# Last stage of a fused attention and mixture-of-experts layer: tiles of 1024 tokens instead of 512, and the residual added between statistics and bias

**Trace summary.** How to read it: one execution, slowest core, us unless ns; L and a number is a source line. 1 busy time by engine, 2 the same in 40 slices (tenths; PEclk the granted TensorE clock), 3 DMA queues, 4 the chain that set the end, 5 groups by cost and what they waited for, 6 DMA issues and landing times. The chain is left out here.

```text
span 2168.8 us, 41948 instructions
## 1 busy us (share of the span) xinstructions
PE 1756.5 (81%) x12055; PEld 1110.0 (51%) x12055; DVE 1355.9 (63%) x2850; ACT 1122.2 (52%) x1954; POOL 866.2 (40%) x1107
## 2 busy tenths in 40 slices
PE   2678888898998998898898897105999999999950
PEld 1333344444444444444444443105999989999940
DVE  5577878888888888888788883253333333333328
ACT  1155466565655656655565664034555555555535
POOL 3001111324323332442432234613666666666648
PEclk9588799999989989989998996557999999999975
DMA  5446535455445454635545441057444444444438
GB/s 166 119 114 190 177 104 157 105 143 157 106 128 140 122 138 113 167 95 141 157 108 148 108 110 50 21 190 232 65 65 66 67 63 67 63 68 63 67 71 271
DMA packets 170786, 254.97 MB, mean 118 GB/s; under 512 B 44832, under 2 KB 108448, under 8 KB 170528
## 3 DMA queue, kind: packets, MB, share of 16 engines
q1 hardware_dynamic: 108208, 144.41, 25.8%
q0 software_dynamic: 45424, 87.85, 18.6%
q10 hardware_dynamic: 17024, 20.97, 3.0%
HBM read 138.98 MB, written 114.16 MB: 117 GB/s over the span
## 5 line engine op out<-in xcount | busy, mean ns | idle before, releaser
L774 ACT ACTIVATE a_probs<-stp 128x512 f32<-128x512 f32 x1024 | 573.4, 598 | 510.1 <-PE stp L682 504.9
L954 DVE TENSOR_REDUCE a_mx<-sm 128x1 f32<-128x512 f32 x1024 | 680.1, 682 | 212.1 <-PE sm L674 209.6
L674 PE MATMUL sm<-k_st,q_st 48*128 48x512 f32 x1024 | 472.0, 514 | 117.7 <-DVE a_mx L954 81.4
L682 PE MATMUL stp<-q_st,k_st 50*128 50x512 f32 x1024 | 461.4, 514 | 26.4 <-DMA q_st<-mt_d 23.9
L674 PEld LDWEIGHTS sm<-k_st,q_st 48*128 48x128 f32 x1024 | 188.4, 204 | 487.6 <-DVE a_mx L954 302.2
L1361 DVE SCALAR_TENSOR_TENSOR e_h<-ps_u,u_scale,e_sg 128x512 f32<-128x512 f32 x144 | 108.1, 751 | 332.1 <-PE ps_u L1272 332.1
L652 PE MATMUL cacc<-a_probs,v_aug 128*32 128x512 f32 x2048 | 310.8, 682 | 1.3 <-ACT a_probs L774 1.2
L1234 POOL DMA_INDIRECT sum_d<-e_yw,e_pair x144 | 230.3, 1599 | 200.2 <-ACT e_yw L1337 168.8
L682 PEld LDWEIGHTS stp<-q_st,k_st 50*128 50x128 f32 x1024 | 184.0, 202 | 44.4 <-issue 19.9
L1223 POOL DMA_INDIRECT e_xg<-xn_d,e_pair x144 | 142.1, 987 | 97.0 <-DMA e_pair<-table_d 53.4
L465 POOL TENSOR_SCALAR a_rs<-a_st 128x4 f32<-128x4 f32 x48 | 11.0, 229 | 425.3 <-DVE a_st L791 425.3
(11 more groups left out here) (210 smaller groups left out, 3155.0 us busy)
## 6 DMA issues: line engine op xcount, KB each, us to landing
qk_d<-a_qk_hi SPq DMA_DIRECT2D x256, 128.0 KB, 2.4
q_st<-qk_d SPq DMA_DIRECT2D x128, 192.0 KB, 3.5
k_st<-qk_d SPq DMA_DIRECT2D x128, 192.0 KB, 4.3
qk_d<-a_qk_lo SPq DMA_DIRECT2D x128, 128.0 KB, 3.9
y_d<-a_y POOLq DMA_DIRECT2D x16, 512.0 KB, 4.8
a_xp<-in_L_attn_hidden_states POOLq DMA_DIRECT2D x16, 512.0 KB, 7.9
a_yp<-y_d POOLq DMA_DIRECT2D x16, 512.0 KB, 8.9
sum_d<-zeros SPq DMA_DIRECT2D x16, 512.0 KB, 3.9
```

What stands on the lines that cost most here:

```text
L674: te.matmul(sm[r % 2][:], q_st[at:at + KR, ga, slot, t * P:(t + 1) * P], k_st[at:at + KR, ga, slot, :], start=True, stop=True).then_inc(sm ...
L682: te.matmul(stp[r % 2][:], k_st[at:at + KM, g, r // 2, j * P:(j + 1) * P], q_st[at:at + KM, g, r // 2, :], start=True, stop=True).then_inc ...
L774: sc.activation(probs[:, j % 2, r, :], stp[r % 2][:], ACT.Exp, scale=HD ** -0.5).then_inc(exp_done, 1)
L954: ve.reduce_max(mx[:, ga % 2, row:row + 1], sm[r % 2][:], AX_X).then_inc(max_done[r % 2], 1)
```

**Old kernel.**

| | before |
|---|---|
| median of runs | 2176.2 us |
| the profiled execution's own time | 2170.3 us |
| its span | 2168.8 us |
| first statistics of the last stage | at 2107.24 us |
| last sum of the last stage begins, and lasts | at 2163.47 us, 1.77 us |
| bn_stats, 64 in all | 22.3 us busy |
| bn_aggr, 64 in all | 5.7 us busy |
| last stage, 2120 to 2140 us: VectorE, GpSimd, ScalarE busy | 19.50, 18.91, 11.74 us of 20 |
| the same stretch: DMA share, rate | 1.00, 322 GB/s |

**Task.**

```python
x = x + _layernorm(_L0_attn_ref(_layernorm(x, axis=-1), ...), axis=-1)
x = x + _layernorm(_L0_ffn_ref(_layernorm(x, axis=-1), router_kernel_DE, kernel_gating_EDF,
                               kernel_up_EDF, kernel_down_EFD), axis=-1)   # <- this residual and norm

def _layernorm(x, axis=-1, eps=1e-05):
    m = jnp.mean(x, axis=axis, keepdims=True)
    v = jnp.var(x, axis=axis, keepdims=True)
    return (x - m) / jnp.sqrt(v + eps)
```

**Change tried.** The tiles are now 4, then seven times 8, then 4 blocks of 128 tokens: nine tiles instead of 16, with three buffers instead of four. The sum is written back into `s`, so `o` is gone, and ScalarE waits for the store of tile i-3 before it writes `s` again. The constant -0.5 has eight columns and is set by GpSimd at the start of the stage. VectorE's order is now stats(i), total(i-1), shifts(i), so the bias belongs to the tile whose statistics were just taken, with its GpSimd step in between; GpSimd's order is rstd_of(i), total(i-1). VectorE still adds the first half of each tile and GpSimd the second.

```diff
-    N, D = T // 512, 4
-    HALVES = (slice(0, 2), slice(2, 4))
+    SIZES = [4] + [8] * (T // P // 8 - 1) + [4]
+    STARTS = [sum(SIZES[:i]) for i in range(len(SIZES))]
+    N, D = len(SIZES), 3
...
-        acc, s, o = (sb(n, [P, D, 4, 256]) for n in ("acc", "s", "o"))
+        acc, s = (sb(n, [P, D, 8, 256]) for n in ("acc", "s"))
...
+                def total(i):
+                    n = SIZES[i]
+                    pool.wait_ge(normed, STARTS[i] + n)
+                    pool.wait_ge(R["x2_ahead_in"], 16 * ahead(T))
+                    own = s[:, i % D, POOL_FROM * n // 8:n]
+                    nc.gpsimd.tensor_tensor(own, own, ahead_rows(i, POOL_FROM * n // 8, n), ALU.add).then_inc(summed_pool, 1)
...
                 for i in range(N):
                     rstd_of(i)
-                    if i >= 2:
-                        total(pool, nc.gpsimd, i - 2, 1)
+                    if i >= 1:
+                        total(i - 1)
...
+                def total(i):
+                    n = POOL_FROM * SIZES[i] // 8
+                    dve.wait_ge(normed, STARTS[i] + n)
+                    dve.wait_ge(R["x2_ahead_in"], 16 * ahead(T))
+                    own = s[:, i % D, 0:n]
+                    nc.vector.tensor_tensor(own, own, ahead_rows(i, 0, n), ALU.add).then_inc(summed_dve, 1)
 
                 for i in range(N):
                     stats(i)
                     if i >= 1:
-                        shifts(i - 1)
-                    if i >= 2:
-                        total(dve, nc.vector, i - 2, 0)
-                shifts(N - 1)
-                for i in range(max(N - 2, 0), N):
-                    total(dve, nc.vector, i, 0)
+                        total(i - 1)
+                    shifts(i)
+                total(N - 1)
...
                 for i in range(N):
                     act.wait_ge(shift, i + 1)
                     if i >= D:
-                        act.wait_ge(summed[0], i - D + 1)
-                        act.wait_ge(summed[1], i - D + 1)
-                    for t in range(4):
+                        stored_all(act, i - D)
+                    for t in range(SIZES[i]):
                         nc.scalar.activation(s[:, i % D, t, :], acc[:, i % D, t, :], ACT.Identity,
                                              bias=nb[:, i % D, t:t + 1], scale=rs[:, i % D, t:t + 1]).then_inc(normed, 1)
-                    if i >= 2:
-                        store(i - 2)
+                    if i >= 1:
+                        store(i - 1)
```

More of the change, by code:

```diff
@@ L1373, in _ @@
                 steps(dve, body)
+POOL_FROM = 4
 def ahead(T):
@@ L1391, in sem, with rows, ahead_rows, stored_all @@
             return ctx.enter_context(nc.semaphore("f_" + name))
-        acc, s, o = (sb(n, [P, D, 4, 256]) for n in ("acc", "s", "o"))
-        raw, st, rs = sb("raw", [P, D, 4, 6]), sb("st", [P, D, 4, 2]), sb("rs", [P, D, 4])
-        nb = sb("nb", [P, D, 4])
+        acc, s = (sb(n, [P, D, 8, 256]) for n in ("acc", "s"))
+        raw, st, rs = sb("raw", [P, D, 8, 6]), sb("st", [P, D, 8, 2]), sb("rs", [P, D, 8])
+        nb, mh = sb("nb", [P, D, 8]), sb("mh", [P, 8])
         acc_in, out_done = [sem(f"acc_in{k}") for k in range(D)], [sem(f"out_done{k}") for k in range(D)]
         bn, agg, rstd, shift = sem("bn"), sem("agg"), sem("rstd"), sem("shift")
[L1398 to L1410, removed]
+        normed, mh_ready = sem("normed"), sem("mh_ready")
+        summed_dve, summed_pool = sem("summed_dve"), sem("summed_pool")
+        def rows(dram, at, n):
+            return dram[at * P:(at + n) * P, :].rearrange("(t p) h -> p t h", p=P)
+        def ahead_rows(i, lo, hi):
+            at = STARTS[i] + lo
+            return R["x2_ahead"][:].rearrange("p n t h -> p (n t) h")[:, at:at + hi - lo, :]
+        def stored_all(eng, i):
+            eng.wait_ge(out_done[i % D], 16 * (i // D + 1))
         with nc.Block() as block:
@@ L1416, in _ @@
                     if i >= D:
-                        sp.wait_ge(normed, 4 * (i - D + 1))
-                    sp.dma_start(acc[:, i % D], rows(sum_d, i)).then_inc(acc_in[i % D], 16)
+                        sp.wait_ge(normed, STARTS[i - D] + SIZES[i - D])
+                    sp.dma_start(acc[:, i % D, 0:SIZES[i]], rows(sum_d, STARTS[i], SIZES[i])).then_inc(acc_in[i % D], 16)
             @block.gpsimd
@@ L1422, in rstd_of @@
                 def rstd_of(i):
-                    r_ = rs[:, i % D, :]
-                    pool.wait_ge(agg, 4 * (i + 1))
+                    n = SIZES[i]
+                    r_ = rs[:, i % D, 0:n]
+                    pool.wait_ge(agg, STARTS[i] + n)
                     if i >= D:
-                        pool.wait_ge(normed, 4 * (i - D + 1))
-                    nc.gpsimd.tensor_scalar(r_, st[:, i % D, :, 1], R["y_scale2"][:], EPS, ALU.mult, ALU.add).then_inc(rstd, 1)
+                        pool.wait_ge(normed, STARTS[i - D] + SIZES[i - D])
+                    nc.gpsimd.tensor_scalar(r_, st[:, i % D, 0:n, 1], R["y_scale2"][:], EPS, ALU.mult, ALU.add).then_inc(rstd, 1)
                     pool.wait_ge(rstd, 3 * i + 1)
-                    nc.gpsimd.tensor_tensor(r_, r_, R["neg_half"][:], ALU.pow).then_inc(rstd, 1)
+                    nc.gpsimd.tensor_tensor(r_, r_, mh[:, 0:n], ALU.pow).then_inc(rstd, 1)
                     pool.wait_ge(rstd, 3 * i + 2)
                     nc.gpsimd.tensor_scalar(r_, r_, R["y_scale"][:], None, ALU.mult).then_inc(rstd, 1)
+                def total(i):
+                    n = SIZES[i]
+                    pool.wait_ge(normed, STARTS[i] + n)
+                    pool.wait_ge(R["x2_ahead_in"], 16 * ahead(T))
+                    own = s[:, i % D, POOL_FROM * n // 8:n]
+                    nc.gpsimd.tensor_tensor(own, own, ahead_rows(i, POOL_FROM * n // 8, n), ALU.add).then_inc(summed_pool, 1)
+                nc.gpsimd.memset(mh[:], -0.5).then_inc(mh_ready, 1)
+                pool.wait_ge(mh_ready, 1)
                 for i in range(N):
                     rstd_of(i)
-                    if i >= 2:
-                        total(pool, nc.gpsimd, i - 2, 1)
-                for i in range(max(N - 2, 0), N):
-                    total(pool, nc.gpsimd, i, 1)
+                    if i >= 1:
+                        total(i - 1)
+                total(N - 1)
             @block.vector
@@ L1445, in stats @@
                         dve.wait_ge(shift, i - D + 1)
-                    for t in range(4):
+                    for t in range(SIZES[i]):
                         nc.vector.bn_stats(raw[:, i % D, t, :], acc[:, i % D, t, :]).then_inc(bn, 1)
-                    for t in range(4):
-                        dve.wait_ge(bn, 4 * i + t + 1)
+                    for t in range(SIZES[i]):
+                        dve.wait_ge(bn, STARTS[i] + t + 1)
                         nc.vector.bn_aggr(st[:, i % D, t, :], raw[:, i % D, t, :]).then_inc(agg, 1)
                 def shifts(i):
+                    n = SIZES[i]
                     dve.wait_ge(rstd, 3 * (i + 1))
                     if i >= D:
-                        dve.wait_ge(normed, 4 * (i - D + 1))
-                    nc.vector.scalar_tensor_tensor(out=nb[:, i % D, :], in0=st[:, i % D, :, 0], scalar=-1.0, in1=rs[:, i % D, :],
+                        dve.wait_ge(normed, STARTS[i - D] + SIZES[i - D])
+                    nc.vector.scalar_tensor_tensor(out=nb[:, i % D, 0:n], in0=st[:, i % D, 0:n, 0], scalar=-1.0, in1=rs[:, i % D, 0:n],
                                                    op0=ALU.mult, op1=ALU.mult).then_inc(shift, 1)
+                def total(i):
[4 more added lines that the diff above has]
+                    nc.vector.tensor_tensor(own, own, ahead_rows(i, 0, n), ALU.add).then_inc(summed_dve, 1)
                 for i in range(N):
@@ L1472, in store @@
                 def store(i):
-                    act.wait_ge(summed[0], i + 1)
-                    act.wait_ge(summed[1], i + 1)
-                    act.dma_start(rows(out, i), o[:, i % D]).then_inc(out_done[i % D], 16)
+                    act.wait_ge(summed_dve, i + 1)
+                    act.wait_ge(summed_pool, i + 1)
+                    act.dma_start(rows(out, STARTS[i], SIZES[i]), s[:, i % D, 0:SIZES[i]]).then_inc(out_done[i % D], 16)
                 for i in range(N):
@@ L1479, in _ @@
                     if i >= D:
-                        act.wait_ge(summed[0], i - D + 1)
-                        act.wait_ge(summed[1], i - D + 1)
-                    for t in range(4):
+                        stored_all(act, i - D)
+                    for t in range(SIZES[i]):
                         nc.scalar.activation(s[:, i % D, t, :], acc[:, i % D, t, :], ACT.Identity,
                                              bias=nb[:, i % D, t:t + 1], scale=rs[:, i % D, t:t + 1]).then_inc(normed, 1)
-                    if i >= 2:
-                        store(i - 2)
-                for i in range(max(N - 2, 0), N):
-                    store(i)
+                    if i >= 1:
```

(2 more changed lines are left out.)

**After the run.** Change in run time: +0.69%.

The changed kernel takes 2197.24 us (median of 15 runs, 2188.2 to 2201.81) against 2179.74 us for the kernel before on the same chips (median of 15, 2171.23 to 2194.5). The two medians lie 17.5 us apart. The ratio worked out over all the runs is 1.0069, with a 95% interval from 1.0052 to 1.0086: about 15 us, or 0.7%, slower, with 11 to 19 us inside the interval.

The account below looks back on a forecast made before the run. The last stage was taken as bound by VectorE and GpSimd together, 7.0 us per 1024 tokens. Six longer periods (9 to 14 us) plus last tiles (5 or 6) were given as 14.5 to 20.5 us: 2193 us, range 2180 to 2200.

Parts of the forecast that it names:

- The pipeline becomes a chain: Last stage: shifts(i) waits for rstd_of(i) of the same iteration, so a large tile takes 8.5 to 9.3 us against 7.0.
- The links: One large tile: statistics 3.2 us, VectorE's sum with multiply-add 1.4, power 1.1 to 1.9, last multiply 0.35, GpSimd's sum with bias 2.4.
- upper bound for the power: GpSimd's power on eight columns: 1.9 us if it grows by column, 1.1 if its 1.04 us is fixed.
- the six periods: Steady part of the last stage: six large-tile periods together cost 9 to 14 us.
- The bias behind the wide sum: GpSimd's 1024-wide sum, 2.37 us, begins some 0.07 us ahead of VectorE's bias; together 2.4 us per tile.
- The ends of the stage: Last tiles: a short tile's bias waits behind a wide sum and 1.5 MB is stored at the end, adding 5 or 6 us.
- The way to the other side: Bias slips in ahead of GpSimd's sum, costs 0.16 us; period falls to about 6.5 us, time would be 2171 us.
- Loads, stores and buffers: Last stage's loads and stores move the same bytes; 8.5 us per tile asks less of the DMA than before.
- The total: Stage 14.5 to 20.5 us longer; kernel 2193 us, about 0.8% more, range 2180 to 2200 us.

**Why the prediction was right, and where its sum was not.**

**The main cause.** The change is slower because VectorE's bias of a tile now needs GpSimd's factors of the same tile, so VectorE sits idle for 2.33 us in each large tile. A tile of 1024 tokens takes 8.90 us instead of 2 x 3.50, and the last stage 77.6 us instead of 61.6. VectorE's time for 1024 tokens, in us from the start of each step to the start of the next, shows where the 1.90 us come from:

| VectorE, us per 1024 tokens | before | after |
|---|---|---|
| statistics | 2 x 1.77 | 3.16 |
| sum | 2 x 0.60 | 1.19 |
| idle until the factors are there | 0 | 2.33 |
| bias, held by GpSimd's sum | 2 x 1.13 | 2.22 |
| together | 7.00 | 8.90 |

The idle time adds 2.33 us and the larger tiles give back 0.4. The hold behind GpSimd's sum costs the same per token before and after, so it is a part of the 8.90 us but not of the growth. With VectorE and GpSimd back in the old order on the large tiles, the stage took 65.1 us and the kernel 1.0019 times the time before (interval 1.0 to 1.0038); with the new order put on the old tiles of 512 tokens, the stage took 86.8 us and the kernel 1.0124 times (1.0088 to 1.0161). There the idle time in front of the bias was 1.69 us, the bias took its old 1.21 us, and a tile took 5.07 us instead of 3.50. The four stages make a small table:

| last stage, us | old order | new order |
|---|---|---|
| tiles of 512, four buffers, own tile for the sum | 61.6 | 86.8 |
| mostly tiles of 1024, three buffers, sum in place | 65.1 | 77.6 |

In both rows the new order costs time, 25.2 and 12.5 us. The wide tiles gain 9.2 us under the new order, where they halve the number of trips through the chain, and lose 3.5 us under the old one. That loss lies at the ends of the stage: cut at the same tokens, the middle took 40.6 us against 42.0 before, but the first 1536 tokens took 1.0 us more and the stretch from the last large tile's bias to the end of the span 4.0 us more. Over that whole stage VectorE waits 15.4 us for loads after the first, and in the kernel before only 0.5 us. Whether the tile size or the three buffers bring these costs at the ends was not separated.

**The pipeline becomes a chain.** The prediction said that the bias of a tile would wait for GpSimd's factors of its own iteration and that the period would be a sum of links. This held. The links, as forecast and as the trace of the changed kernel has them from start to start: statistics 3.2 and 3.16 us; VectorE's sum with GpSimd's multiply-add behind it 1.4 and 1.41; the power 1.1 to 1.9 and 1.77 (of which 1.67 is the instruction); the last multiply 0.35 and 0.27; GpSimd's sum with the bias behind it 2.4 and 2.29. The forecast's upper bound for the power, called growth by column, leaves a fixed part without saying so, as twice 1.04 us would be 2.1; the measured value fell between its bounds. Together 8.5 to 9.3 were forecast and 8.90 us measured. Over the six periods that is 11.4 us more than the kernel before takes for the same tokens (53.4 against 12 x 3.50 = 42.0), inside the forecast 9 to 14.

**The bias behind the wide sum.** The prediction said that GpSimd's sum, the next instruction behind the factors, would again begin 0.07 us ahead of the bias and hold it for its whole length. In the trace the sum starts at 2153.60 us and the bias at 2153.67 us, and both end within 0.02 us of each other. That this is a hold and not a wait for something else was shown on the changed kernel by one added wait, which lets GpSimd's sum begin only after the bias: the bias fell from 2.29 to 0.17 us, the period from 8.90 to 6.77 us, and the stage from 77.6 to 65.1 us. The Trainium skill, in "SBUF — State Buffer", section "Who interferes with whom", has the rule: a VectorE instruction with two SBUF inputs and a GpSimd instruction that reads SBUF exclude each other for the whole instruction, and "Issue order, not op shape, decides who blocks." The traces agree on both counts: the bias, which reads the mean and the factor from SBUF, takes 2.29 us when it comes second and 0.17 us when it comes first, and GpSimd's multiply-add takes 1.15 us behind VectorE's sum and, on the same eight columns with only VectorE's statistics beside it, 0.28 us. The statistics, with one input tile, took 2.71 us beside GpSimd's sum and 2.70 us without it.

**The ends of the stage, where the sum was off.** The prediction put 5 or 6 us at the last tiles, from a last bias held by a wide sum and from 1.5 MB to be stored at the end. What lies outside the six periods came near to that in size, 16.0 - 11.4 = 4.6 us, but by luck, as its place was another. The last bias took 0.16 us: GpSimd's sum of the tile before still had to wait for ScalarE's eight activations and started 0.6 us later than the bias, so it could not hold it. From the end of the last wide bias to the end of the span the changed kernel took 13.05 us, and the kernel before 11.01 us from the same token on, so the end cost 2.0 us. Of these, 1.3 us lie behind the last sum, which is followed by 4.9 us instead of 3.6. So the term for the last tiles was too large by 3 to 4 us. The other 2.7 us are at the start, for which the prediction had no term: the first 1536 tokens took 11.19 us to the end of their last bias (2118.09 to 2129.28 us) instead of 8.53 us (2107.24 to 2115.77), since the chain is there from the first tile on.

**The way to the other side.** The prediction said that with the bias ahead of GpSimd's sum the period would fall to about 6.5 us and the time to 2171 us. The changed kernel with that order forced had a period of 6.77 us, but took 2184.02 us beside 2180.4 us for the kernel before, 1.0029 times as long (1.0001 to 1.0058). The price was mis-sized in the prediction itself: six periods shorter by 0.5 us give 3 us, not 5, and the ends are left out. In the trace the middle of this stage took 1.4 us less than before, and the two ends 1.6 and 3.4 us more.

**Loads, stores and buffers.** The prediction said that the same bytes at a slower pace would ask less of the DMA. The DMA share, 1.00 between 2120 and 2140 us of the kernel before, was 0.67 and 0.71 in two stretches of the steady part after, and with four buffers instead of three the period stayed at 8.90 us and the kernel at 1.0079 times the time before (1.0047 to 1.011), no better than with three.

**The total.** 2193 us was forecast, in a range from 2180 to 2200; 2197.24 us was measured beside 2179.74 us for the kernel before. The kernel before itself moved by 3.5 us between the first runs and these. The stage grew by 16.0 us, inside the forecast 14.5 to 20.5. That forecast is a slip of half a microsecond above its own terms: 9 to 14 and 5 to 6 us make 14 to 20.

**What to carry to other kernels.**

Before reordering one engine's stream, ask for each instruction when its inputs are made: a small one moved from "one tile ago" to "this tile" brings the other engine's latency into the stream, here 2.33 us of idle time per tile. Then look at which instruction of the other engine is released at the same moment; where the two exclude each other, the order of release decides whether 0.17 us of work takes 0.17 or 2.29. Wider tiles do not shorten such a hold per token (1.21 us on 512 tokens, 2.29 us on 1024), and they shorten a chain only as far as its links have fixed parts: under the new order 1024 tokens took 8.90 us in one tile and 10.14 us in two. The ends of the stage count too: with wide tiles and the hold taken out, the middle of the stage was 1.4 us shorter than before and the ends together 5.0 us longer.

**What the runs showed of the hardware that was not expected.**

GpSimd's power grows with its columns in part only: 1038 ns for 4 columns and 1666 ns for 8, so 157 ns for each further column and, on a straight line through the two, about 410 ns of fixed cost. The last multiply took 303 ns on 4 columns in the kernel before and 314 ns on 8 in the one after. And making GpSimd wait for VectorE's 0.17 us bias cost GpSimd only 0.29 us a tile, which returned 2.13 us a tile to VectorE. Since the kernel before has the same hold, such a wait might help it too; that was not run, and its DMA share was 1.00 already.
